# Attention over image columns on one core: probability halves transposed by DMA, and scores taken from f32 q and k

## The chip, the cores and the metric

One core of a Trainium2 chip runs the kernel. The metric is device time in microseconds from launch to end. TensorE (PE) multiplies matrices and writes to PSUM, VectorE (DVE), ScalarE (ACT) and GpSimd (POOL) work element by element, and SyncE (SP) issues transfers that run on 16 shared DMA engines. Each engine takes its own instructions in order, and semaphores tie the engines together.

## The reference

```python
# x: (16, 128, 256, 64) = (B, C, H, W), f32
n = group_norm(x, 32 groups, no affine, eps 1e-5)
q, k, v = (relu(w @ n + b) for wq, wk, wv)           # 1x1 convolutions over C
attn = softmax(einsum('bwhc,bwgc->bwhg', q, k) / sqrt(C), axis=-1)
out  = einsum('bwhg,bwgc->bwhc', attn, v)            # one 256 x 256 attention for each column w
x = x + relu(wfc @ out + bfc)
```

There are 16 x 64 = 1024 attentions of 256 x 256 with 128 channels.

## The kernel before

A sample of x (128 channels x 16384 positions, 8 MiB) stays whole in SBUF in `X[buf]`, two samples deep, and moves in 8 chunks of 1 MiB. The work on a sample is cut into 32 pairs of columns (PAIR = 2), so that one pair has 512 positions. There are 512 pairs in all, and every engine runs one `step(i, ...)` per pair, i being the pair; what is called a step here is that period. Inside one step the engines work on different pairs: xn three pairs ahead, q, k, v two ahead, wfc times v one ahead, scores and softmax of pair i, transposes and output one behind.

To keep precision at f16 speed, operands are split into an f16 high half and an f16 low half (the rest after the high half), and a product is three f16 matmuls: high with high, high with low, low with high. One step of PE is, in its order: eight 128 x 128 transposes of the probabilities of pair i - 1 into t_ps; the scores of pair i from q_hi, q_lo, k_hi, k_lo (12 matmuls of 256 columns, written by `product` at L218); v, q and k of pair i + 2 (9 matmuls of 512 columns, L218); wfc times v in f32 (L268; 4 in the code, 8 in the trace); and the output u_ps of pair i - 1 (12 matmuls of 256 columns, L218). ACT makes xn, x_hi, q and q_hi, k_hi, the exponentials (L320), fv_hi and pT_hi (L302, out of PSUM). DVE makes row maxima, k, v, fv_lo, pT_lo (L493, out of PSUM), the result (L474) and the statistics of the next sample. POOL makes q_lo (L373), k_lo (L376), x_lo (L387) and multiplies the probabilities by the reciprocal sums (L381).

Of a finished sample, POOL issues one accumulating transfer per step that adds x from memory to the result in SBUF (`add_x`, L364), in steps p = 2 to 9 of the next sample. SP does nothing but chunks: it waits until chunk c is added, stores it (L189), waits for the store to land, loads the chunk of two samples on (L195), and goes to the next chunk. Nothing else is issued by SP in the loops. DVE needs the loaded chunks later in the sample, for statistics.

Of the kernel before, what the change touches and what calls it, by code (L numbers as in the profile page):

```python
# [28 lines left out]
PAIR = 2  # L29
CHUNKS = 8  # L30
LEAD = 3
GROUPS = 32
EPS = 1e-5


def build(nc, x, wq, bq, wk, bk, wv, bv, wfc, bfc, out):
# [17 lines left out]
    with ExitStack() as ctx:  # L54
# [16 lines left out]
        q_hi = [sb(f"q_hi{n}", [C, PAIR, H], F16) for n in range(2)]  # L71
        q_lo = [sb(f"q_lo{n}", [C, PAIR, H], F16) for n in range(2)]
        k_hi = [sb(f"k_hi{n}", [C, PAIR, H], F16) for n in range(2)]
        k_lo = [sb(f"k_lo{n}", [C, PAIR, H], F16) for n in range(2)]
# [5 lines left out]
        pT_hi, pT_lo = (sb(name, [128, PAIR, HALVES, H], F16) for name in ("pT_hi", "pT_lo"))  # L80
# [24 lines left out]
        q_ps, k_ps, vf_ps, u_ps = bank("q_ps"), bank("k_ps"), bank("vf_ps"), bank("u_ps")  # L105
        q_hw, k_hw, v_hw = (t[:, :].rearrange("c (h w) -> c h w", w=PAIR) for t in (q_ps, k_ps, vf_ps))
        q_wh, k_wh, v_wh = (t[:, :].rearrange("c (h w) -> c w h", w=PAIR) for t in (q_ps, k_ps, vf_ps))
# [3 lines left out]
        t_ps = ctx.enter_context(nc.psum_tensor("t_ps", [128, PAIR, HALVES, H], F32))  # L111

# [12 lines left out]
        q_hi_done, q_lo_done, k_hi_done, k_lo_done = sem("q_hi_done"), sem("q_lo_done"), sem("k_hi_done"), sem("k_lo_done")  # L125
# [5 lines left out]
        t_in_psum = sem("t_in_psum")  # L131
        pT_hi_done, pT_lo_done = sem("pT_hi_done"), sem("pT_lo_done")
# [7 lines left out]
        def live(j):  # L140

            return not isinstance(j, int) or 0 <= j < N

# [31 lines left out]
        def _(sp):  # L175
# [16 lines left out]
            def load(s, buf, c):  # L192

                sp.wait_ge(stored[c], (s - 1) * 16)
# [3 lines left out]
            with sp.Fori(0, B - 3, 2) as s0:  # L198
                for buf in range(2):
                    s = s0 + buf  # L200
                    for c in range(CHUNKS):
                        sp.wait_ge(x_added[c], (s + 1) * 16)
                        store(s, buf, c)
                        load(s + 2, buf, c)
            for c in range(CHUNKS):
                sp.wait_ge(x_added[c], (B - 1) * 16)
                store(B - 2, 0, c)
# [7 lines left out]
        def _(pe):  # L215
# [9 lines left out]
            def step(i, par):  # L225
                nxt = 1 - par
                if live(i - 1):

                    wait(pe, pT_lo_done, i - 1)
                    for w in range(PAIR):  # L230
                        wait(pe, probs_done[w], i)
                        for a in range(HALVES):
                            for b in range(HALVES):
                                last = nc.tensor.transpose(t_ps[:, w, b, a * 128:(a + 1) * 128],  # L234
                                                           probs[nxt][w][:, a, b * 128:(b + 1) * 128], ident[:, :])
                    last.then_inc(t_in_psum, 1)
                if live(i):

                    wait(pe, q_lo_done, i + 1)
                    wait(pe, k_lo_done, i + 1)  # L240
# [9 lines left out]
                if live(i + 2):  # L250

                    wait(pe, x_lo_done, i + 3)
                    if not live(i):
                        wait(pe, v32_done, i + 2)
                    wait(pe, fv_lo_done, i + 1)
                    product(v_hw, qkv_passes(2, par)).then_inc(v_in_psum, 1)
                    wait(pe, q32_done, i + 2)
                    product(q_hw, qkv_passes(0, par)).then_inc(q_in_psum, 1)
                    wait(pe, k32_done, i + 2)
                    product(k_hw, qkv_passes(1, par)).then_inc(k_in_psum, 1)  # L260
                if live(i + 1):

                    wait(pe, v32_done, min(i + 3, N) if isinstance(i, int) else i + 3)
                    if not live(i + 2):
                        wait(pe, fv_lo_done, i + 1)
                    for t in range(PAIR * HALVES):
                        w, tok = t // HALVES, slice(t % HALVES * 128, (t % HALVES + 1) * 128)
                        last = nc.tensor.matmul(vf_ps[:, t * C:(t + 1) * C], v32[nxt][:, w, tok], wT[:, 3, :],  # L268
                                                start=True, stop=True)
                    last.then_inc(fv_in_psum, 1)  # L270
                if live(i - 1):

                    wait(pe, fv_lo_done, i)
                    wait(pe, y_done, i - 1)
                    wait(pe, pT_lo_done, i)
                    for w in range(PAIR):
                        last = product(u_ps[:, w * H:(w + 1) * H],
                                       [(values[nxt][:, w * HALVES + b, :], pT[:, w, b, :]) for b in range(HALVES)
                                        for values, pT in ((fv_hi, pT_hi), (fv_lo, pT_hi), (fv_hi, pT_lo))])
# [8 lines left out]
            steps(pe, step, -2, N)  # L288

        @block.scalar  # L290
        def _(act):
            def step(i, par, buf, p, s):
                nxt = 1 - par
                if live(i):
                    wait(act, fv_in_psum, i + 1)
                    wait(act, u_in_psum, i - 1)
                    nc.scalar.activation(fv_hi[par][:, :, :].rearrange("p t c -> p (t c)"), vf_ps[:, :],
                                         ACT.Copy).then_inc(fv_hi_done, 1)
                if live(i - 1):
                    wait(act, u_in_psum, i - 1)  # L300
                    wait(act, t_in_psum, i)
                    nc.scalar.activation(pT_hi[:, :, :, :].rearrange("p w b h -> p (w b h)"),  # L302
                                         t_ps[:, :, :, :].rearrange("p w b h -> p (w b h)"),
                                         ACT.Copy).then_inc(pT_hi_done, 1)
                if live(i + LEAD):
                    ahead = isinstance(p, int) and p + LEAD >= PAIRS
                    col = (p + LEAD - PAIRS if ahead else p + LEAD) * PAIR
                    xb = 1 - buf if ahead else buf
                    if isinstance(p, int) and p + LEAD in (0, PAIRS):
                        wait(act, shift_done, s + 2 if ahead else 1)  # L310
                    wait(act, x_lo_done, i + 2)
                    nc.scalar.activation(xn[nxt][:, :, :], Xhw[xb][:, :, bass.ds(col, PAIR)], ACT.Identity,  # L312
                                         bias=shift[xb][:, :], scale=rstd[xb][:, :]).then_inc(xn_done, 1)
                if live(i):
                    for w in range(PAIR):
                        wait(act, max_done[w], i + 1)
                        wait(act, t_in_psum, i - 1)
# [5 lines left out]
                if live(i + 3):  # L323
                    wait(act, xn_done, i + 4)
                    wait(act, k_in_psum, i + 2)
                    nc.scalar.activation(x_hi[nxt][:, :, :], xn[nxt][:, :, :], ACT.Copy).then_inc(x_hi_done, 1)  # L326
                if live(i + 2):
                    wait(act, q_in_psum, i + 3)
                    wait(act, q_lo_done, i + 2)
                    nc.scalar.activation(q32[:, :, :], q_wh, ACT.Relu, bias=bq_scaled[:, :],  # L330
                                         scale=SCALE).then_inc(q32_done, 1)
                    wait(act, q32_done, i + 3)
                    wait(act, s_in_psum[1], i + 1)
                    nc.scalar.activation(q_hi[par][:, :, :], q32[:, :, :], ACT.Copy).then_inc(q_hi_done, 1)  # L334
                    wait(act, k32_done, i + 3)
                    nc.scalar.activation(k_hi[par][:, :, :], k32[:, :, :], ACT.Copy).then_inc(k_hi_done, 1)  # L336

            def sample(s, buf, loads):
# [3 lines left out]
                with act.Fori(2, PAIRS - LEAD - 1, 2) as p:  # L342
                    step(base + p, 0, buf, p, s)
                    step(base + p + 1, 1, buf, p + 1, s)
                for p in range(PAIRS - LEAD - 1, PAIRS):
# [8 lines left out]
        def _(pool):  # L354
# [11 lines left out]

            def step(i, par, buf, p, s):
                nxt = 1 - par
                if isinstance(p, int) and p == 28 and not (isinstance(s, int) and s == B - 1):
# [198 lines left out]
```

## Time and profile before

| | |
|---|---|
| runs shown | 3503.32 us median of 3 (3497.75 to 3504.47) |
| the profiled execution | 3500.32 us, its span 3498.5 us |
| PE busy | 95% |
| ACT, DVE, POOL busy | 92%, 90%, 83% |
| mean granted TensorE clock | 0.996 |
| DMA engines, share of the span | about 40%, in bursts, one burst per sample |

The page gives busy times per engine, the chain of work that ended last, and groups of instructions. A matmul's own duration (mean ns) is longer than the distance from it to the next, because matmuls are pipelined: what a matmul costs PE is read from the starts in the timeline. Busy DMA time is the time that packets took, as a share of 16 engines.

### The profile page before, as it was taken

The page shows a single profiled execution, that of the slowest core. Times are in us where ns is not written, and L with a number is a line of the kernel's source. Part 1 is how long each engine was busy: PE and PEld are TensorE (multiplying, and loading weights), DVE is VectorE, ACT ScalarE, POOL GpSimd, SP SyncE. Part 2 cuts the span into 40 slices and gives each one's busy share as a digit, 9 for nine tenths or more (in the row PEclk, how much of TensorE's full clock was granted, in tenths as well). Part 3 has the DMA queues.
Part 4 walks back from the last instruction along what each step waited for, and adds up shares of the span by engine and source line. Part 5 has one row for each costly group of instructions (what it writes and reads, how often), then busy time and mean ns, then how long its engine had stood idle before and what let it go on. Part 6 is the DMA issues. An engine that isn't in the chain of part 4 may idle for free.

```text
span 3498.5 us, 80655 instructions
## 1 busy us (share of the span) xinstructions
PE 3339.7 (95%) x25092; PEld 2597.2 (74%) x25092; DVE 3142.1 (90%) x5380; ACT 3234.7 (92%) x7682; POOL 2900.0 (83%) x2718
## 2 busy tenths in 40 slices
PE   5999999999999999999999999999999999999996
PEld 4777777777777777777777777777777777777774
DVE  6998989899898998989989899898999989899885
ACT  5999999999999999999999999999999999999995
POOL 4888888888988888888888888888888888888874
PEclk9999999999999999999999999999999999999998
DMA  4007236081550906418073270723608155090602
GB/s 196 0 0 207 82 93 195 1 234 55 123 165 10 251 28 153 135 36 253 0 185 103 65 223 0 210 78 94 195 0 235 53 124 165 12 251 25 161 31 96
DMA packets 55413, 395.54 MB, mean 113 GB/s; under 512 B 6656, under 2 KB 7168, under 8 KB 7168
## 3 DMA queue, kind: packets, MB, share of 16 engines
q1 hardware_dynamic: 38016, 268.72, 21.5%
q0 software_dynamic: 17280, 125.84, 18.1%
q14 instruction: 114, 0.93, 0.1%
q8 instruction: 3, 0.05, 0.0%
HBM read 260.31 MB, written 134.22 MB: 113 GB/s over the span
## 4 chain that ended last, share of the span: by engine, by line
PE 65%; DMA 20%; DVE 6%; issue 4%; ACT 2%; POOL 1%; SPq 0%; ACTq 0%; DVEq 0%; POOLq 0%
PE u_ps L218 16%; DMA out_x<-x_sample 12%; PE s_ps L218 11%; PE vf_ps L268 9%; PE t_ps L234 9%; DMA x_sample<-in_x 7%; PE vf_ps L218 7%; PE k_ps L218 7%; PE q_ps L218 7%; DVE fv_lo L477 1%; DVE pieces L417 1%; ACT probs_w L320 1%; DVE pT_lo L493 1%; DVE u_ps L469 1%; ACT xn L312 0%
## 5 line engine op out<-in xcount | busy, mean ns | idle before, releaser
L381 POOL TENSOR_TENSOR probs_w<-probs_w,rsum_w 128x512 f32<-128x512 f32 x1024 | 1064.6, 1040 | 527.8 <-DVE rsum_w L459 514.3
L320 ACT ACTIVATE probs_w<-s_ps,negmax_w 128x256 f32<-128x256 f32 x2048 | 937.5, 473 | 47.2 <-DVE negmax_w L482 47.0
L482 DVE TENSOR_REDUCE negmax_w<-s_ps 128x2 f32<-128x512 f32 x1024 | 684.0, 690 | 29.5 <-PE s_ps L218 2.2
L302 ACT ACTIVATE pT_hi<-t_ps 128x1024 f16<-128x1024 f32 x512 | 523.8, 1023 | 123.9 <-PE t_ps L234 123.9
L373 POOL TENSOR_TENSOR q_lo<-q,q_hi 128x512 f16<-128x512 f32 x512 | 628.4, 1227 | 3.0 <-ACT q_hi L334 2.9
L376 POOL TENSOR_TENSOR k_lo<-k,k_hi 128x512 f16<-128x512 f32 x512 | 627.3, 1225 | 0.2 <-ACT k_hi L336 0.2
L493 DVE TENSOR_TENSOR pT_lo<-t_ps,pT_hi 128x1024 f16<-128x1024 f32 x512 | 616.4, 1204 | 0.7 <-ACT pT_hi L302 0.7
L218 PE MATMUL u_ps<-pT_hi,fv_hi 128*128 128x256 f16 x2048 | 557.2, 272 | 44.1 <-DVE pT_lo L493 7.4
L387 POOL TENSOR_TENSOR x_lo<-xn,x_hi 128x512 f16<-128x512 f32 x512 | 596.0, 1164 | 2.1 <-ACT x_hi L326 2.1
L268 PEld LDWEIGHTS vf_ps<-wT,v 128*128 128x128 f32 x4096 | 537.0, 191 | 74.6 <-DVE v L487 11.5
L218 PE MATMUL u_ps<-pT_lo,fv_hi 128*128 128x256 f16 x2048 | 558.6, 273 | 0.0
L218 PE MATMUL s_ps<-k_hi,q_lo 128*128 128x256 f16 x2048 | 558.2, 273 | 0.0
L218 PE MATMUL s_ps<-k_hi,q_hi 128*128 128x256 f16 x2048 | 558.2, 273 | 0.0
L218 PE MATMUL s_ps<-k_lo,q_hi 128*128 128x256 f16 x2048 | 558.2, 273 | 0.0
L218 PE MATMUL u_ps<-pT_hi,fv_lo 128*128 128x256 f16 x2048 | 558.1, 273 | 0.0
L268 PE MATMUL vf_ps<-wT,v 128*128 128x128 f32 x4096 | 539.8, 275 | 0.1
L234 PE MATMUL t_ps<-ident,probs_w 128*128 128x128 f32 x4096 | 531.3, 273 | 0.3 <-POOL probs_w L381 0.3
L474 DVE TENSOR_SCALAR x_sample<-u_ps,b_raw 128x512 f32<-128x512 f32 x480 | 357.0, 744 | 178.4 <-PE u_ps L218 164.2
L234 PEld LDWEIGHTS t_ps<-ident,probs_w 128*128 128x128 f32 x4096 | 464.1, 141 | 6.5 <-POOL probs_w L381 0.6
L312 ACT ACTIVATE xn<-x_sample,shift,rstd 128x512 f32 (+1 forms) x512 | 422.8, 826 | 26.4 <-POOL shift L359 26.4
L320 ACT ACTIVATION_READ_ACCUMULATOR probs_w<-s_ps,negmax_w 128x1 f32 x2048 | 425.5, 208 | 0.0
L487 DVE TENSOR_SCALAR v<-vf_ps,b_raw 128x512 f32<-128x512 f32 x512 | 383.8, 750 | 5.8 <-PE vf_ps L218 5.8
(63 smaller groups left out, 6482.5 us busy)
## 6 DMA issues: line engine op xcount, KB each, us to landing
x_sample<-in_x SPq DMA_DIRECT2D x128, 1024.0 KB, 6.4
out_x<-x_sample SPq DMA_DIRECT2D x128, 1024.0 KB, 8.5
x_sample<-in_x POOLq DMA_DIRECT2D x120, 1024.0 KB, 11.6
w_raw<-in_L_conv_wq SPq DMA_DIRECT2D x1, 64.0 KB, 4.5
w_raw<-in_L_conv_wk SPq DMA_DIRECT2D x1, 64.0 KB, 4.2
w_raw<-in_L_conv_wv SPq DMA_DIRECT2D x1, 64.0 KB, 4.0
w_raw<-in_L_conv_wfc SPq DMA_DIRECT2D x1, 64.0 KB, 3.7
b_raw<-in_L_conv_bq SPq DMA_DIRECT2D x1, 0.5 KB, 3.4
```

The lines of the kernel that those rows point to most:

```text
L218: last = nc.tensor.matmul(psum, stationary, moving, start=(n == 0), stop=(n == len(pairs) - 1))
L234: last = nc.tensor.transpose(t_ps[:, w, b, a * 128:(a + 1) * 128], probs[nxt][w][:, a, b * 128:(b + 1) * 128], ident[:, :])
L268: last = nc.tensor.matmul(vf_ps[:, t * C:(t + 1) * C], v32[nxt][:, w, tok], wT[:, 3, :], start=True, stop=True)
L302: nc.scalar.activation(pT_hi[:, :, :, :].rearrange("p w b h -> p (w b h)"), t_ps[:, :, :, :].rearrange("p w b h -> p (w b h)"), ACT.Copy). ...
L312: nc.scalar.activation(xn[nxt][:, :, :], Xhw[xb][:, :, bass.ds(col, PAIR)], ACT.Identity, bias=shift[xb][:, :], scale=rstd[xb][:, :]).then ...
L320: last = nc.scalar.activation(probs[par][w][:, a, :], s_ps[w][:, a * H:(a + 1) * H], ACT.Exp, bias=negmax[w][:, a:a + 1], accum_out=sums[w ...
L373: nc.gpsimd.tensor_tensor(q_lo[nxt][:, :, :], q32[:, :, :], q_hi[nxt][:, :, :], ALU.subtract).then_inc(q_lo_done, 1)
L376: nc.gpsimd.tensor_tensor(k_lo[nxt][:, :, :], k32[:, :, :], k_hi[nxt][:, :, :], ALU.subtract).then_inc(k_lo_done, 1)
L381: nc.gpsimd.tensor_tensor(probs[par][w][:, :, :], probs[par][w][:, :, :], rsum[w][:, :].rearrange("p (a o) -> p a o", o=1).to_broadcast([1 ...
L387: nc.gpsimd.tensor_tensor(x_lo[nxt][:, :, :], xn[nxt][:, :, :], x_hi[nxt][:, :, :], ALU.subtract).then_inc(x_lo_done, 1)
L482: nc.vector.tensor_reduce(negmax[w][:, :], s_ps[w][:, :].rearrange("p (a g) -> p a g", g=H), AX.X, ALU.max, negate=True).then_inc(max_done ...
L493: nc.vector.tensor_tensor(pT_lo[:, :, :, :].rearrange("p w b h -> p (w b h)"), t_ps[:, :, :, :].rearrange("p w b h -> p (w b h)"), pT_hi[: ...
```

## The change

The eight PE transposes, their PSUM tile t_ps, and the two passes that read it (pT_hi on ACT, pT_lo on DVE) go. In their place ACT writes the f16 high halves of the probabilities (`high_half`) and POOL the low halves (`low_half`), both in SBUF, into one tile p16 of 128 x 2048 f16, and SP issues one transposing transfer per step from p16 to pT (512 KB, both halves, both columns of the pair). The split of q and k into halves goes: the scores are 4 matmuls in the code with f32 operands. PE consumes pT one step later than before (`live(i - 2)`), and DVE writes the result one step later. q, k, v are made one pair ahead instead of two. PE's order in a step becomes scores, q, k, wfc times v, v, output. POOL's adds are in steps p = 3 to 10 (ADD), and SP, which now runs step by step, takes up the store of chunk c in step 6 + c (STORE) and its load in step 8 + c (LOAD), each behind a wait of its own (`hold`), in one instruction stream with the transposes.

```diff
-LEAD = 3
+LEAD = 2
+ADD, STORE, LOAD = 3, 6, 8
...
-        pT_hi, pT_lo = (sb(name, [128, PAIR, HALVES, H], F16) for name in ("pT_hi", "pT_lo"))
+        p16 = [sb(f"p16_{n}", [128, 2, PAIR, HALVES, H], F16) for n in range(2)]
+        pT = [sb(f"pT{n}", [128, 2, PAIR, HALVES, HALVES, 128], F16) for n in range(2)]
...
+            def hold(semaphore, value):
+                wait(sp, semaphore, value)
+                sp.sem_inc(turn, 1)
+
+            def step(i, par, buf, p, s):
+                nxt = 1 - par
+                if live(i - 1):
+
+                    hold(u_in_psum, i - 2)
+                    hold(p_hi_done, 2 * i)
+                    hold(p_lo_done, 2 * i)
+                    sp.dma_start_transpose(pT[nxt][:, :, :, :, :, :].rearrange("p n w a b h -> p (n w a b) h"),
+                                           p16[nxt][:, :, :, :, :].rearrange("p n w a h -> p (n w a h)")).then_inc(pT_in[nxt], 16)
+                if isinstance(s, int) and (s == 0 or s == B):
+                    return
+
+                if STORE <= p < STORE + CHUNKS:
+                    hold(x_added[p - STORE], s * 16)
+                    store(s - 1, 1 - buf, p - STORE)
+                if LOAD <= p < LOAD + CHUNKS and not (isinstance(s, int) and s == B - 1):
+                    hold(stored[p - LOAD], s * 16)
+                    load(s + 1, 1 - buf, p - LOAD)
...
-                    for w in range(PAIR):
-                        wait(pe, probs_done[w], i)
-                        for a in range(HALVES):
-                            for b in range(HALVES):
-                                last = nc.tensor.transpose(t_ps[:, w, b, a * 128:(a + 1) * 128],
-                                                           probs[nxt][w][:, a, b * 128:(b + 1) * 128], ident[:, :])
-                    last.then_inc(t_in_psum, 1)
...
                         for a in range(HALVES):
-                            rows = slice(a * 128, (a + 1) * 128)
-                            last = product(s_ps[w][:, a * H:(a + 1) * H],
-                                           [(q_hi[par][:, w, rows], k_hi[par][:, w, :]),
-                                            (q_hi[par][:, w, rows], k_lo[par][:, w, :]),
-                                            (q_lo[par][:, w, rows], k_hi[par][:, w, :])])
+                            last = nc.tensor.matmul(s_ps[w][:, a * H:(a + 1) * H], q32[:, w, a * 128:(a + 1) * 128],
+                                                    k32[:, w, :], start=True, stop=True)
...
+                if live(i - 2):
+
+                    wait(pe, fv_lo_done, i - 1)
+                    wait(pe, y_done, i - 2)
+                    wait(pe, pT_in[par], transposes(i - 2, par))
                     for w in range(PAIR):
                         last = product(u_ps[:, w * H:(w + 1) * H],
...
+            def high_half(i, par, w):
+
+                wait(act, probs_done[w], i + 1)
+                wait(act, pT_in[par], transposes(i - 2, par))
+                nc.scalar.activation(p16[par][:, 0, w, :, :], probs[par][w][:, :, :], ACT.Copy).then_inc(p_hi_done, 1)
...
+            def low_half(i, par, w):
+
+                wait(pool, p_hi_done, 2 * i + w + 1)
+                wait(pool, pT_in[par], transposes(i - 2, par))
+                nc.gpsimd.tensor_tensor(p16[par][:, 1, w, :, :], probs[par][w][:, :, :], p16[par][:, 0, w, :, :],
+                                        ALU.subtract).then_inc(p_lo_done, 1)
...
-                if live(i + 1):
-                    wait(pool, q_hi_done, i + 2)
-                    nc.gpsimd.tensor_tensor(q_lo[nxt][:, :, :], q32[:, :, :], q_hi[nxt][:, :, :],
-                                            ALU.subtract).then_inc(q_lo_done, 1)
-                    wait(pool, k_hi_done, i + 2)
-                    nc.gpsimd.tensor_tensor(k_lo[nxt][:, :, :], k32[:, :, :], k_hi[nxt][:, :, :],
-                                            ALU.subtract).then_inc(k_lo_done, 1)
+                if live(i - 1):
+                    low_half(i - 1, nxt, 0)
+                    low_half(i - 1, nxt, 1)
...
-                        nc.scalar.activation(q_hi[par][:, :, :], q32[:, :, :], ACT.Copy).then_inc(q_hi_done, 1)
-                        nc.scalar.activation(k_hi[par][:, :, :], k32[:, :, :], ACT.Copy).then_inc(k_hi_done, 1)
```

## Rows read from the trace of the kernel before

**Rows 1.** The page, busy time of each engine over the whole span.

```profile
PE 3339.7 (95%) x25092; PEld 2597.2 (74%) x25092; DVE 3142.1 (90%) x5380; ACT 3234.7 (92%) x7682; POOL 2900.0 (83%) x2718
```

**Rows 2.** The page, the chain that ended last, by engine.

```profile
PE 65%; DMA 20%; DVE 6%; issue 4%; ACT 2%; POOL 1%; SPq 0%; ACTq 0%; DVEq 0%; POOLq 0%
```

**Rows 3.** Timeline of PE, one step without transfers: start, duration, line, operation, count.

```profile
1524.16 0.27 PE L218 MATMUL s_ps<-k_hi,q_hi 128*128 128x256 f16 x1
...
1525.47 0.38 PE L218 MATMUL vf_ps<-x_hi,wT_hi 128*128 128x512 f16 x1
1525.69 0.38 PE L218 MATMUL vf_ps<-x_hi,wT_lo 128*128 128x512 f16 x1
...
1527.41 1.05 PE L268 MATMUL vf_ps<-wT,v 128*128 128x128 f32 x8
1528.54 0.27 PE L218 MATMUL u_ps<-pT_hi,fv_hi 128*128 128x256 f16 x1
...
1529.85 1.04 PE L234 MATMUL t_ps<-ident,probs_w 128*128 128x128 f32 x8
1530.72 0.27 PE L218 MATMUL s_ps<-k_hi,q_hi 128*128 128x256 f16 x1
```

**Rows 4.** Groups by line and shape: count, busy us, mean ns of one, idle before.

```profile
L302 ACT ACTIVATE pT_hi<-t_ps 128x1024 f16<-128x1024 f32 x512 | 523.8, 1023 | 123.9 <-PE t_ps L234 123.9
L334 ACT ACTIVATE q_hi<-q 128x512 f16<-128x512 f32 x512 | 323.0, 631 | 16.3
L336 ACT ACTIVATE k_hi<-k 128x512 f16<-128x512 f32 x512 | 314.4, 614 | 0.7 <-DVE k L502 0.7
L326 ACT ACTIVATE x_hi<-xn 128x512 f16<-128x512 f32 x512 | 329.2, 643 | 0.1
L493 DVE TENSOR_TENSOR pT_lo<-t_ps,pT_hi 128x1024 f16<-128x1024 f32 x512 | 616.4, 1204 | 0.7 <-ACT pT_hi L302 0.7
L373 POOL TENSOR_TENSOR q_lo<-q,q_hi 128x512 f16<-128x512 f32 x512 | 628.4, 1227 | 3.0 <-ACT q_hi L334 2.9
L376 POOL TENSOR_TENSOR k_lo<-k,k_hi 128x512 f16<-128x512 f32 x512 | 627.3, 1225 | 0.2 <-ACT k_hi L336 0.2
```

**Rows 5.** Timelines of ACT and POOL in the same step: the last exponentials, one probability product.

```profile
1527.77 0.21 ACT L320 ACTIVATION_READ_ACCUMULATOR probs_w<-s_ps,negmax_w 128x1 f32 x1
1528.54 1.04 POOL L381 TENSOR_TENSOR probs_w<-probs_w,rsum_w 128x512 f32<-128x512 f32 x1 [0.15 <-DVE rsum_w L459]
```

**Rows 6.** Transfers between 1568 and 1616 us: queue, packets, MB, share; then issues and median landing.

```profile
q0 software_dynamic: 977, 7.09, 71.9%
q1 hardware_dynamic: 769, 5.64, 30.0%
x_sample<-in_x POOLq DMA_DIRECT2D x6, 1024.0 KB, 12.2
out_x<-x_sample SPq DMA_DIRECT2D x3, 1024.0 KB, 16.5
```

**Rows 7.** The page, DMA queues over the span, and one of the small issues at its start.

```profile
q1 hardware_dynamic: 38016, 268.72, 21.5%
q0 software_dynamic: 17280, 125.84, 18.1%
b_raw<-in_L_conv_bq SPq DMA_DIRECT2D x1, 0.5 KB, 3.4
```

**Rows 8.** SP's instructions from 1556 us: its queue in one sample.

```profile
1566.42 0.34 SPq L189 DMA_DIRECT2D out_x<-x_sample  x1
1575.45 0.34 SPq L195 DMA_DIRECT2D x_sample<-in_x  x1
1575.98 0.35 SPq L189 DMA_DIRECT2D out_x<-x_sample  x1
1592.59 0.34 SPq L195 DMA_DIRECT2D x_sample<-in_x  x1
```

**Rows 9.** Whose wait SP's own queue is in, over the span: us in total, times, longest.

```profile
SPq L195 <- DMA out_x<-x_sample: 1162.1, 112, 18.1
```

More of the change, by code:

```diff
@@ L192, in load, with blocks, transposed, sample @@
             def load(s, buf, c):
-                sp.wait_ge(stored[c], (s - 1) * 16)
                 sp.dma_start(X[buf][:, c * CHUNK:(c + 1) * CHUNK],
                              x_dram[s, :, c * CHUNK:(c + 1) * CHUNK]).then_inc(loaded[buf][c], 16)
[L198 to L207, printed above, removed]
+            def blocks(tile):
+                return tile.rearrange("p w a h -> p (w a h)")
+            def transposed(tile):
+                return tile.rearrange("p w a b h -> p (w a b) h")
+            def hold(semaphore, value):
[17 more added lines that the diff above has]
+                    load(s + 1, 1 - buf, p - LOAD)
+            def sample(s, buf, loads):
+                for p in range(PAIRS):
+                    step(s * PAIRS + p, p % 2, buf, p, s)
+            samples(sp, step, sample, N)
             sp.wait_ge(y_done, N)
@@ L250, in step @@
[L250 to L260, printed above, removed]
@@ L276, in step @@
                     for w in range(PAIR):
                         last = product(u_ps[:, w * H:(w + 1) * H],
-                                       [(values[nxt][:, w * HALVES + b, :], pT[:, w, b, :]) for b in range(HALVES)
-                                        for values, pT in ((fv_hi, pT_hi), (fv_lo, pT_hi), (fv_hi, pT_lo))])
+                                       [(values[par][:, w * HALVES + b, :], pT[par][:, half, w, :, b, :])
+                                        for b in range(HALVES)
+                                        for values, half in ((fv_hi, 0), (fv_lo, 0), (fv_hi, 1))])
@@ L287, in _ @@
             pe.wait_ge(wT_done, 3)
-            steps(pe, step, -2, N)
+            steps(pe, step, -1, N + 1)
         @block.scalar
         def _(act):
+            def high_half(i, par, w):
+                wait(act, probs_done[w], i + 1)
+                wait(act, pT_in[par], transposes(i - 2, par))
+                nc.scalar.activation(p16[par][:, 0, w, :, :], probs[par][w][:, :, :], ACT.Copy).then_inc(p_hi_done, 1)
             def step(i, par, buf, p, s):
                 nxt = 1 - par
[L294 to L298, printed above, removed]
-                if live(i - 1):
[L300 to L307, printed above, removed]
@@ L308, in step @@
+                if live(i - 1):
+                    high_half(i - 1, nxt, 1)
+                if live(i + 2):
+                    ahead = isinstance(p, int) and p + 2 >= PAIRS
+                    col = (p + 2 - PAIRS if ahead else p + 2) * PAIR
                     xb = 1 - buf if ahead else buf
-                    if isinstance(p, int) and p + LEAD in (0, PAIRS):
+                    if isinstance(p, int) and p + 2 in (0, PAIRS):
                         wait(act, shift_done, s + 2 if ahead else 1)
-                    wait(act, x_lo_done, i + 2)
@@ L410, in _ @@
             normaliser(0, 0)
-            samples(pool, step, sample, N - 1)
+            samples(pool, step, sample, N)
         @block.vector
@@ L503, in step, with statistics_of @@
+                if live(i - 1):
+                    wait(dve, fv_hi_done, i)
+                    nc.vector.tensor_tensor(fv_lo[nxt][:, :, :].rearrange("p t c -> p (t c)"), fv_ps[:, :],
+                                            fv_hi[nxt][:, :, :].rearrange("p t c -> p (t c)"),
+                                            ALU.subtract).then_inc(fv_lo_done, 1)
+                if statistic:
+                    statistic(s + 1, 1 - buf)
+            def statistics_of(measured, buf, loads):
                 for n in measured:
@@ L544, in _ @@
                 part(0, 0)
-            samples(dve, step, sample, N + 1)
+            samples(dve, step, sample, N + 2)
 _INS = ["x", "L0_conv_wq", "L0_conv_bq", "L0_conv_wk", "L0_conv_bk", "L0_conv_wv", "L0_conv_bv",
```

153 lines of the change are left out of this document (73 added, 80 removed).

## The prediction

> **What bounds the kernel now.** I read the engines' busy time first [rows 1]: PE is busy for 95% of the span, ACT for 92%, DVE for 90%, so all are close and PE is first. The chain that ended last [rows 2] gives PE 65% and DMA 20%; that DMA share is the burst of chunk transfers which runs beside PE, so I took a step without transfers to see what sets the pace. In it [rows 3] the scores start at 1524.16 and the next step's scores at 1530.72: 6.56 us a step, without a gap on PE. The same rows give the costs by starts: the 12 score matmuls 1525.47 - 1524.16 = 1.31 us; a 512-column f16 matmul 0.215 us, so nine of them 1.94; wfc times v 1.13; u 1.31; the eight transposes 0.87. Sum 6.56. So PE bounds the quiet steps. 512 x 6.56 = 3359; the profiled span is 3498.5, so 140 us lie elsewhere: start, end, and bubbles in the steps around a new sample.
>
> The other resource that matters is the DMA engines. Over the span they are busy for 18.1 + 21.5 = 40% [rows 7], but not evenly: between 1568 and 1616 us they are at 102% [rows 6]. They are full there, and nothing suffers, since only chunks wait for chunks.
>
> **The change on PE.** The transposes leave: -0.87 us a step. The scores become f32. The trace shows f32 matmuls of 128 columns only: 4 in the code are 8 in the trace, in 1.13 us, 0.14 each [rows 3], and an f32 transpose of 128 columns costs 0.87 / 8 = 0.109, the same as an f16 matmul of 256 columns (1.31 / 12). So an f32 pass takes twice the time per column, and there are two passes. A score matmul of 256 columns is then 2 x 0.215 = 0.43 us, four of them 1.72, against 1.31: +0.41 (if the 0.03 by which each wfc pass exceeds 0.109 is paid too, +0.65). Net on PE: -0.46, bounded by -0.22. New quiet step 6.10 us.
>
> **The change on the other engines.** ACT loses pT_hi, q_hi and k_hi and gains two high halves of 128x512, priced as x_hi [rows 4]: (3234.7 - 523.8 - 323.0 - 314.4 + 2 x 329.2) / 512 = 5.34 us a step. DVE loses pT_lo: (3142.1 - 616.4) / 512 = 4.93. POOL swaps q_lo and k_lo for two low halves of the same size [rows 4]: it stays at 2900 / 512 = 5.66. None reaches 6.10. POOL has 0.4 us to spare, and ACT's wait for POOL (high half behind the probability product) costs nothing while the pipeline is two steps deep: counted from the start of the scores, the exponentials of pair j end at 3.8 [rows 5], POOL's second product ends at about 5.4, the high half at 6.1, the low half at 7.3. SP issues the transfer there. PE wants it for u of j in step j + 2, which begins at 12.2, behind 1.72 + 1.29 + 1.13 + 0.65 = 4.8 us of other matmuls: at 17.0. So a transfer may take 9.7 us to land before a quiet step grows.
>
> **The new transfer.** 512 KB a step, 512 times, have no row. Call T the time of all 16 engines that it takes. Bound from below: plain 1 MiB transfers cost, in the full stretch, 30.0% of 48 us for 5.64 MB, 2.7 us per MiB [rows 6], so 1.35 us for 512 KB. Bound from above by the dearest row: accumulating transfers cost 71.9% of 48 us for 7.09 MB, 5.1 us per MiB, so 2.6 us for 512 KB. Below the lower end I see nothing, since every byte still passes the same engines; above the upper one it may well lie, because a transpose cuts rows into small pieces, and no row shows that. I take 2.6. Landing adds about 3 us, as the 0.5 KB transfer shows with 3.4 [rows 7]: 6 us, under the 9.7. In quiet steps it is hidden.
>
> The Trainium skill ("Advanced Engine Details and Errata", X-Bar Transpose (TRN2)) has transposing DMAs as fast as regular ones, 350 to 400 GB/s; an estimate by that page is 1.4 us for 512 KB, the lower end, and its sum would be near 3530. "DMA: Bandwidth & Descriptors", Latency and other measured facts, gives an effective 261 GB/s; the estimate is 2.0 us and the sum 3630. No run here shows either yet.
>
> **Where it isn't hidden.** The transposes stand in one queue with stores and loads, and share the engines with the adds, which fill them already [rows 6]. Take the stretch from the first add (POOL, step 3) to the point where SP waits for stored[7] (step 15). SP can't pass that wait, and issue the next transpose, before the engines have done: 8 adds, 8 x 5.1 = 40.8; 8 stores and the 5 loads queued ahead of the last store, 13 x 2.7 = 35.1; 11 transposes, 28.6; and the landing, about 3. Sum 107.6 us. Twelve steps of 6.10 give 73.2. The rest, 34.4 us, is spent waiting: SP's hold stops the transposes, pT_in is late, PE stands before u, and with it everything, POOL's next add too. Before, the same store waits (up to 18.1 us, 1162 in all [rows 8, 9]) held back no one. They are now longer than the two steps, 12.2 us, from store to hold. T = 1.35 gives 20.7 us.
>
> **Sum.** 512 x 6.10 = 3123. Of the 140 us I keep start and end and drop the bubbles of about 3.6 us in each of 15 samples, which the stall covers: 86. Stalls: 15 x 34.4 = 516. Span 3725, and 2 us around it as in the profiled execution (3500.3 for 3498.5), 3727; the median of the runs shown is 3 us over the profiled one: 3730. With T = 1.35 it is 3522; with the f32 scores at their upper price the quiet steps grow and the stall shrinks, within 30 us.
>
> **Rivals.** First, the stretch absorbs the transfers (the other side). The bursts are not bound by the engines: busy time there is packets waiting for each other, and the adds are paced by something else. For it: early in a burst one add alone lands long after the engines could have moved it. Then stalls fall to nearly 2 us a sample: 3123 + 86 + 30 + 5 = 3245. It decides by the stall: under (3498 - 3209) / 15 = 19 us a sample the change wins. Against it: 102% busy and a landing of 16.5 us for stores [rows 6].
>
> Second, the transfer is dearer than any row, T of 3 to 6.1. The stall is 20.7 + 11 (T - 1.35): for T = 4, 50 us, 3960; at T = 6.1 the engines are full all the time, a sample takes 8 x 5.1 + 16 x 2.7 + 32 x 6.1 = 279 us, 4470 in all.
>
> Third, the transfer is handled block by block, 16 blocks of 128 x 128 after each other. SP's issue of one transfer takes 0.34 us [rows 8], 16 of them 5.4; if a block also pays its own trip, about 1.3 us or more (under half of the 3.4 of a small transfer), T is over 20 us and each step is that long: 512 x 21 = 10,800. The Trainium skill ("VectorE: DVE Perf Modes", The three transpose paths) lists 1309 ns for a 128x128 block by DMA, which read as a rate gives the same; its text of 90% of DMA bandwidth speaks against that reading.
>
> Fourth, PE's gain isn't seen: the chain ACT, POOL, ACT, POOL, SP adds a wait each step, or POOL (0.4 us to spare, less where it writes adds) becomes the bound; a quiet step stays at 6.6, and if the bursts cost little, the time is 3500.
>
> **How the numbers follow.** Forecast (T up to 3, stalls of 16 to 39 us, 3450 to 3800): 0.46. Dearer transfer (3800 to 4480): 0.26. Block by block (above): 0.10. Absorbed: 0.12. No gain on PE: 0.06. The range 3430 to 4480 leaves out about 0.2. A measurement can tell 0.2%, 7 us, from no change. Faster by more: 0.12, with 0.05 from the forecast's low end and 0.02 from the fourth, 0.19. Within: 0.04. Slower: 0.77.
>
> **What would show it.** PE: 8 score passes 0.215 us apart, a quiet step of 6.1. DMA queue 1 grows by 512 x T: at 2.6 us its share is 21.5% x 3498 + 1331, some 56% of 3727. Waits: PE u_ps on the transposing transfer (pT), over 400 us, all in steps 6 to 16 of a sample; SP on stored and x_added beside it. After idle time of several us the granted clock may sink in the stretch. I am wrong if DMA is under 70% busy in the bursts, or if u waits in quiet steps.

## The result, and the profile after

| | before | after |
|---|---|---|
| time, median | 3502.45 us (4 runs, 3497.75 to 3504.47) | 4546.63 us (4 runs, 4470.41 to 4607.68) |
| ratio | | 1.282, 95% interval 1.273 to 1.290 |
| the profiled execution | 3500.32, span 3498.5 | 4470.41, span 4468.7 |
| mean granted TensorE clock | 0.996 | 0.867 |

The medians are of all four runs; of those after, two (4588.09 and 4607.68) fell in a slower state, so the ratio and its interval are of the other two. The kernel is 28% slower. Forecast was 3730, with 3430 to 4480 as the range: the direction was right, the size far off. Below, the changed kernel is always its profiled execution, 4470.41 us.

The page after, with engine busy times (against [rows 1]), the DMA queues ([rows 7]) and the chain ([rows 2]):

```profile
PE 3220.8 (72%) x18948; PEld 2380.2 (53%) x18948; DVE 2636.1 (59%) x4868; ACT 2807.0 (63%) x7170; POOL 2886.6 (65%) x2718
...
q1 hardware_dynamic: 1102976, 537.22, 61.8%
q0 software_dynamic: 17280, 125.84, 21.2%
...
SPq 30%; PE 29%; DMA 16%; issue 8%; POOL 7%; ACT 5%; DVE 4%; POOLq 0%; ACTq 0%; DVEq 0%
SPq L216 27%; DMA pT<-p 16%; PE s_ps L259 9%; PE u_ps L243 7%; PE fv_ps L275 4%; PE q_ps L243 3%; PE k_ps L243 3%; PE v_ps L243 3%; POOL p L381 3%; POOL probs_w L403 3%; ACT probs_w L332 3%; SPq L192 2%; POOL x_lo L393 1%; SPq L196 1%; DVE negmax_w L492 1%
```

Every engine has less work than before, PE by 119 us and DVE by 506, and none is busy for more than 72%. The chain was 65% PE and now is 30% SP's queue, nearly all at L216, the line of the transposing transfer. The waits say the same thing (who waited for whom, total, times, longest):

```profile
PE u_ps L243 <- DMA pT<-p: 1130.4, 119, 38.5
DVE x_sample L488 <- PE u_ps L243: 1126.7, 115, 39.8
ACT p L308 <- DMA pT<-p: 1089.8, 116, 37.7
```

That is 119 waits in 512 steps, up to 38.5 us each. Landings, from issue to the last byte, were 4.3 us in the median but up to 51.4 for transposes, and 21.1 in the median for adds (the first line is of transposes: count, and SP's time in one in ns, least, median and most; the last is of adds):

```profile
L216 SPq DMA_TRANSPOSE pT<-p x512: 1317/1922/33940, 48.8 to 4438.2; - x171
DMA to landing us min/median/max: 4.2/4.3/51.4
...
DMA to landing us min/median/max: 8.8/21.1/45.0
```

Quiet steps don't wait. The timeline of PE in one, as in [rows 3]:

```profile
1581.76 1.89 PE L259 MATMUL s_ps<-k,q 128*128 128x256 f32 x8
1583.49 0.38 PE L243 MATMUL q_ps<-x_hi,wT_hi 128*128 128x512 f16 x1
...
1584.79 1.05 PE L275 MATMUL fv_ps<-wT,v 128*128 128x128 f32 x8
1585.68 0.38 PE L243 MATMUL v_ps<-x_hi,wT_hi 128*128 128x512 f16 x1
...
1587.64 1.89 PE L259 MATMUL s_ps<-k,q 128*128 128x256 f32 x8
```

A quiet step is 1587.64 - 1581.76 = 5.88 us, against 6.56 before. So the part of the change that was meant to free PE did, and 512 x 5.88 = 3011. With 86 for start and end, as in the prediction, the rest of the span is 4468.7 - 3011 - 86 = 1372 us, 91 for each of 15 samples.

SP's instructions in one sample show where they are (start, duration, line, count):

```profile
1658.28 53.21 SPq L216 DMA_TRANSPOSE pT<-p  x3
1711.82 0.35 SPq L192 DMA_DIRECT2D out_x<-x_sample  x1
1716.65 5.37 SPq L216 DMA_TRANSPOSE pT<-p  x1
...
1723.86 20.07 SPq L216 DMA_TRANSPOSE pT<-p  x1
1744.17 4.04 SPq L192 DMA_DIRECT2D out_x<-x_sample  x1
...
1764.02 18.97 SPq L216 DMA_TRANSPOSE pT<-p  x1
...
1784.57 6.53 SPq L216 DMA_TRANSPOSE pT<-p  x1
```

The first add of the sample was issued by POOL at 1659.29. From there three transposes in a row hold SP for 53.21 us, and later single ones for 20.07 and 18.97; once the adds are through, one with a store and a load beside it takes 6.5. What SP waits for in between is other engines, which stand for pT themselves, and never a store or an add that has to land (L207 is the wait of `hold`; these are all its entries, in us in total, times, longest):

```profile
SPq L207 <- PE u_ps L243: 731.8, 309, 10.0
SPq L207 <- POOL p L381: 610.7, 351, 3.9
SPq L207 <- ACT p L308: 208.6, 138, 26.6
```

So SP isn't stopped by its holds on chunks: it sits in the transposing instruction itself. What the DMA engines moved in three stretches, only transposes (1550 to 1600), a transpose beside adds and no other chunk (1672 to 1696), and transposes beside stores and loads (1496 to 1528). Columns of a queue are packets, MB, share of 16 engines; of an issue, count and median us to landing:

```profile
DMA packets 18619, 4.71 MB, mean 94 GB/s; under 512 B 18617, under 2 KB 18617, under 8 KB 18617
q1 hardware_dynamic: 18617, 4.69, 49.7%
pT<-p SPq DMA_TRANSPOSE x9, 4.3
...
DMA packets 891, 1.26 MB, mean 53 GB/s; under 512 B 760, under 2 KB 760, under 8 KB 760
q1 hardware_dynamic: 746, 0.19, 61.2%
q0 software_dynamic: 145, 1.07, 48.8%
pT<-p SPq DMA_TRANSPOSE x1, 47.4
...
DMA packets 9467, 10.45 MB, mean 326 GB/s; under 512 B 8448, under 2 KB 8448, under 8 KB 8448
q1 hardware_dynamic: 9466, 10.44, 106.8%
pT<-p SPq DMA_TRANSPOSE x5, 8.7
```

A transpose alone costs 49.7% x 50 / 9 = 2.76 us of the 16 engines. Beside adds, both kinds together move 1.26 MB in 24 us, 53 GB/s, and the engines count as busy for 110%. In such a stretch busy doesn't mean moving: packets are held. A transposing packet takes 49.7% x 50 x 16 / 18,617 = 0.021 us of an engine alone and 61.2% x 24 x 16 / 746 = 0.315 us here, on average.

Three theories were set against each other. P: a transposing and an accumulating transfer in flight together hold each other up. Q: any transfer of POOL's queue does that. V: the engines are only full, by volume.

### The profile page after: what moved, and what is told of

Its sections match the earlier page's. It is cut to its first block, busy times and chain, and to the rows that moved or that the text cites. A ratio compares the mean times of both kernels' runs of the same rounds, so it can differ in the third digit from the quotient of the medians.

```text
span 4468.7 us, 72128 instructions
## 1 busy us (share of the span) xinstructions
PE 3220.8 (72%) x18948; PEld 2380.2 (53%) x18948; DVE 2636.1 (59%) x4868; ACT 2807.0 (63%) x7170; POOL 2886.6 (65%) x2718
## 3 DMA queue, kind: packets, MB, share of 16 engines
q1 hardware_dynamic: 1102976, 537.22, 61.8%
## 4 chain that ended last, share of the span: by engine, by line
SPq 30%; PE 29%; DMA 16%; issue 8%; POOL 7%; ACT 5%; DVE 4%; POOLq 0%; ACTq 0%; DVEq 0%
SPq L216 27%; DMA pT<-p 16%; PE s_ps L259 9%; PE u_ps L243 7%; PE fv_ps L275 4%; PE q_ps L243 3%; PE k_ps L243 3%; PE v_ps L243 3%; POOL p L381 3%; POOL probs_w L403 3%; ACT probs_w L332 3%; SPq L192 2%; POOL x_lo L393 1%; SPq L196 1%; DVE negmax_w L492 1%
## 5 line engine op out<-in xcount | busy, mean ns | idle before, releaser
L381 POOL TENSOR_TENSOR p<-probs_w,p 128x512 f16<-128x512 f32 x1024 | 1170.1, 1169 | 1163.7 <-ACT p L308 1141.2
L243 PE MATMUL u_ps<-pT,fv_hi 128*128 128x256 f16 x4096 | 838.7, 292 | 1132.9 <-DMA pT<-p 1130.4
L308 ACT ACTIVATE p<-probs_w 128x512 f16<-128x512 f32 x1024 | 627.6, 638 | 1173.6 <-DMA pT<-p 1089.8
L243 PEld LDWEIGHTS u_ps<-pT,fv_hi 128*128 128x128 f16 x4096 | 425.0, 104 | 1309.9 <-issue 637.2
L259 PE MATMUL s_ps<-k,q 128*128 128x256 f32 x4096 | 1060.5, 405 | 53.1 <-ACT q L338 52.3
L259 PEld LDWEIGHTS s_ps<-k,q 128*128 128x128 f32 x4096 | 803.0, 207 | 181.8 <-ACT q L338 70.3
L243 PE MATMUL u_ps<-pT,fv_lo 128*128 128x256 f16 x2048 | 598.2, 292 | 0.0
L275 PEld LDWEIGHTS fv_ps<-wT,v 128*128 128x128 f32 x4096 | 537.9, 192 | 76.0 <-issue 2.8
L275 PE MATMUL fv_ps<-wT,v 128*128 128x128 f32 x4096 | 539.8, 275 | 2.0 <-DVE fv_lo L511 2.0
L500 DVE TENSOR_SCALAR k<-k_ps,b_raw 128x512 f32<-128x512 f32 x512 | 384.2, 750 | 30.5 <-PE k_ps L243 22.6
## 6 DMA issues: line engine op xcount, KB each, us to landing
x_sample<-in_x POOLq DMA_DIRECT2D x120, 1024.0 KB, 21.1
```

The lines of the kernel that those rows point to most:

```text
L243: last = nc.tensor.matmul(psum, stationary, moving, start=(n == 0), stop=(n == len(pairs) - 1))
L259: last = nc.tensor.matmul(s_ps[w][:, a * H:(a + 1) * H], q32[:, w, a * 128:(a + 1) * 128], k32[:, w, :], start=True, stop=True)
L275: last = nc.tensor.matmul(fv_ps[:, t * C:(t + 1) * C], v32[nxt][:, w, tok], wT[:, 3, :], start=True, stop=True)
L308: nc.scalar.activation(p16[par][:, 0, w, :, :], probs[par][w][:, :, :], ACT.Copy).then_inc(p_hi_done, 1)
L381: nc.gpsimd.tensor_tensor(p16[par][:, 1, w, :, :], probs[par][w][:, :, :], p16[par][:, 0, w, :, :], ALU.subtract).then_inc(p_lo_done, 1)
L500: nc.vector.tensor_scalar(k32[:, :, :], k_wh, b_raw[:, 1:2], 0.0, ALU.add, ALU.max).then_inc(k32_done, 1)
```

## The experiments

All are edits of the changed kernel, but for the last one.

**e1, plain loads in place of the adds.**

```diff
-                nc.gpsimd.dma_start(X[buf][...], x_dram[...],
-                                    accum_op=ALU.add).then_inc(x_added[c], 16)
+                nc.gpsimd.dma_start(X[buf][...], x_dram[...]).then_inc(x_added[c], 16)
```

> The chunk transfers of POOL lose the accumulation and become plain loads of x of the same size on the same queue (left out: x isn't added to the result, it overwrites it). Theory P, the pair of a transposing and an ACCUMULATING transfer in flight blocks both: the long transposes (up to 51 us to landing) go, a store-and-load step stays at 8.1 us as in the changed kernel, and the time falls to 3500 to 3800. Rival Q, any transfer of POOL's queue beside a transpose does it: the transposes stay at tens of us, time 4300 to 4600. Rival V, only the volume counts: 120 adds of 5.1 us become 2.7 us of engine time each, 288 us less, time near 4200.

Measured: 3787 us (one run), 684 less. The longest landing of a transpose falls from 51.4 to 31.0 us, POOL's median from 21.1 to 9.0:

```profile
PE u_ps L243 <- DMA pT<-p: 522.4, 85, 23.6
...
DMA to landing us min/median/max: 4.2/4.3/31.0
...
x_sample<-in_x POOLq DMA_DIRECT2D x120, 1024.0 KB, 9.0
```

The time is in P's range, at its upper end. P alone isn't all, though: it had said that long transposes go, and 37 of over 20 us remain, as Q had it. Those all have chunks of SP beside them as well. With nothing beside them but plain loads of POOL's queue, 45 transposes land in 6.5 us at most. So plain chunks of POOL's queue hold transposes up too, but only in a fuller stretch, and less than accumulating ones.

**e2, a plain copy in place of the transpose.**

```diff
-                    sp.dma_start_transpose(pT[nxt][...].rearrange("p n w a b h -> p (n w a b) h"),
-                                           p16[nxt][...].rearrange("p n w a h -> p (n w a h)")).then_inc(pT_in[nxt], 16)
+                    sp.dma_start(pT[nxt][...].rearrange("p n w a b h -> p (n w a b h)"),
+                                 p16[nxt][...].rearrange("p n w a h -> p (n w a h)")).then_inc(pT_in[nxt], 16)
```

> The transposing transfer becomes a plain copy of the same 512 KB from p16 to pT on the same queue, with the same waits (left out: the probabilities aren't transposed, so the output is not the attention). Accumulating adds stay. Theory P: plain copies don't block adds, landing stays under 15 us, and the time is that of full engines in the burst, 3300 to 3650. Rival V, volume: the copy still moves 512 KB a step, so the bursts still cost tens of us per sample, time over 4000.

Measured: 3496 us (one run), 975 less, with the same bytes, adds and waits.

```profile
q1 hardware_dynamic: 111744, 537.18, 37.8%
pT<-p SPq DMA_DIRECT2D x512, 512.0 KB, 2.9
...
PE u_ps L243 <- DMA pT<-p: 258.2, 73, 12.0
```

The same 537 MB go in 111,744 packets, not 1,102,976, and no wait of PE for pT exceeds 12 us. V falls, also if it is counted in engine time: 11 transfers a sample at 1.35 in place of 2.76 us are 15 x 11 x 1.41 = 233 us, not 975. One part of what was expected missed: copies land in up to 23.7 us, not under 15, where stores and loads stand before them. By spans, (3493.8 - 3011 - 86) / 15 = 26 us a sample are left; the sum of the prediction gives 20.7 for a copy at T = 1.35. So with plain copies beside adds, engine times do add up, to within some us a sample.

**e3, no adds.**

```diff
-                    hold(x_added[p - STORE], s * 16)
+                    hold(y_done, s * PAIRS)
...
-                    add_x(s - 1, 1 - buf, p - ADD)
+                    pass
```

> POOL issues no adds, SP's stores wait for the last result of the sample in place of the add (left out: x isn't added to the result in 15 of 16 samples). Theory P: all stalls over 7 us to landing go; 512 steps of 5.87 us = 3005, start and end 86, and 8 steps per sample with a store, a load and a transpose at 8.1 us, 15 x 8 x 2.2 = 264: 3355, between 3300 and 3420. Rival S, transposes are also slow by themselves or beside plain stores and loads when SP's sequencer is held: over 3600. Rival V: the adds' 120 x 5.1 = 612 us go from 4470: 3860.

Measured: 3310 us (one run). No transpose lands later than 9.6 us:

```profile
L216 SPq DMA_TRANSPOSE pT<-p x512: 1317/1842/6772, 49.0 to 3277.6; - x171
DMA to landing us min/median/max: 4.2/4.3/9.6
```

By spans, (3308.1 - 3011 - 86) / 15 = 14 us a sample remain, most of them from the steps of 8.0 us in which a store and a load stand beside a transpose. There are six of those in a sample (8 to 13), not the eight of the expectation: 6 x 2.1 = 13. The adds' presence is worth 91 - 14 = 77 us a sample; their own engine time is 41.

**e4, the additions on DVE.** The condition at the result's step is dropped so that every sample takes the path of the last one; the rest as e3.

```diff
-                    if isinstance(s, int) and (s == B or s == B - 1 and not behind):
+                    if True:
...
-                        wait(dve, relu_done, i - 2 - (B - 1) * PAIRS)
+                        wait(dve, relu_done, i - 2)
```

> The adds leave the DMA engines: DVE adds x to the result in every sample, as both kernels do in the last one (bias and relu in PSUM, then one addition into SBUF), one DVE instruction of 0.7 us more a step; SP's stores wait for the last result. The whole computation is done. Theory P: as without adds, plus DVE: (2636 / 512 = 5.15) + 0.7 = 5.85 us a step on average, but 6.4 in the 16 steps with two pieces of statistics, 16 x 0.5 x 15 = 120 us more where these aren't the DMA-bound ones: 3350 to 3500, at most equal to the kernel before. Rival V: near 3900. A DVE that becomes the bound everywhere would give over 3550.

Measured: 3400.43 us median, ratio 0.9705, interval 0.9689 to 0.9721. Nothing is left out here, and it is 3% faster than the kernel before.

**e5, the chunks spread as well.**

```diff
-ADD, STORE, LOAD = 3, 6, 8
+ADD, STORE, LOAD = 3, 4, 7
...
-                if STORE <= p < STORE + CHUNKS:
+                if p in range(STORE, STORE + 2 * CHUNKS, 2):
                     hold(y_done, s * PAIRS)
-                    store(s - 1, 1 - buf, p - STORE)
+                    store(s - 1, 1 - buf, (p - STORE) // 2)
```

and the same for the loads.

> The kernel with the additions on DVE, and the chunks spread: the store of chunk c in step 4 + 2c, its load in step 7 + 2c, so one 1 MiB transfer beside each transpose and not two. If those steps are bound by the engines (2.7 + 2.7 + 2.7 = 8.1 us), they fall to 5.4 us of engine time, under the 5.87 of PE, and up to 15 x 8 x 2.2 = 264 us go, less what DVE keeps with its statistics: 3400 falls to 3200 to 3300. Rival: SP is held by a transpose beside any chunk (6.5 us), the steps stay near 8 us and twice as many have a chunk: 3400 to 3600.

Measured: 3275.38 us median, ratio 0.9343, interval 0.9328 to 0.9359: the best version, 6.6% faster than before. SP's queue, and the landing of transposes:

```profile
1490.34 1.77 SPq L216 DMA_TRANSPOSE pT<-p  x1
1492.82 0.47 SPq L196 DMA_DIRECT2D x_sample<-in_x  x1
1496.17 1.99 SPq L216 DMA_TRANSPOSE pT<-p  x1
...
DMA to landing us min/median/max: 4.2/4.3/5.6
```

With one chunk beside it a transpose holds SP for at most 2.8 us and lands within 5.6. The rival (SP held for 6.5) falls. PE is busy 95% again. Between 1504 and 1584 us DVE is busy 78.86 of 80 us: in the steps with two pieces of statistics it is now the bound, at about 6.15 us a step. (PE counts as busy for 79.66 there, but where PE sets the pace its step is 5.88.)

**e6, adds and transposes never together.**

```diff
+                if ADD < p <= ADD + CHUNKS and not (isinstance(s, int) and s in (0, B)):
+                    hold(x_added[p - ADD - 1], s * 16)
                 if live(i - 1):
...
+                    wait(pool, pT_in[nxt], transposes(i - 1, nxt))
                     add_x(s - 1, 1 - buf, p - ADD)
```

> The changed kernel with adds and transposes never in flight together: POOL issues the add of a step only after that step's transpose has landed, and SP the next transpose only after the add has. Theory P, being in flight together is what stretches them: the longest landing of a transpose falls from 51 to under 15 us and the adds' median from 21 to 9 to 13. The time stays high, since each of 8 steps now holds 4.3 + 9 to 12 us in a row: 15 x 8 x 8 to 10 us over 3300, 4100 to 4500. Rival: the stretch comes from queues or from SP's sequencer, and long landings of over 20 us remain.

Measured: 4251 us (one run). The landings (min, median, max of the transpose; median of the add):

```profile
DMA to landing us min/median/max: 4.2/4.3/9.5
...
x_sample<-in_x POOLq DMA_DIRECT2D x120, 1024.0 KB, 8.1
```

The longest transpose goes from 51.4 to 9.5 us and the add from 21.1 to 8.1, with the same transfers on the same queues. It is being in flight together that stretches both. The waits in a row cost most of what they save: (4249.8 - 3011 - 86) / 15 = 77 us a sample are left, against 91. A part of it goes with PE's clock: PE counts as busy for 3377.1 us, 301 more than in e3 for the same 18,948 instructions, at a mean granted clock of 0.896 against 0.986.

**e7, half the transpose.**

```diff
-                    sp.dma_start_transpose(pT[nxt][:, :, :, :, :, :].rearrange("p n w a b h -> p (n w a b) h"),
-                                           p16[nxt][:, :, :, :, :].rearrange("p n w a h -> p (n w a h)")).then_inc(pT_in[nxt], 16)
+                    sp.dma_start_transpose(pT[nxt][:, 0, :, :, :, :].rearrange("p w a b h -> p (w a b) h"),
+                                           p16[nxt][:, 0, :, :, :].rearrange("p w a h -> p (w a h)")).then_inc(pT_in[nxt], 16)
...
-                                        for values, half in ((fv_hi, 0), (fv_lo, 0), (fv_hi, 1))])
+                                        for values, half in ((fv_hi, 0), (fv_lo, 0), (fv_hi, 0))])
```

> Only the high halves are transposed, 256 KB a step; the third pass of the output reads the high half again (left out: the low halves of the probabilities). If the loss is paid per transposing packet while an add is in flight, the 1160 us between the changed kernel and the one without adds halve: 3280 + 580 = 3860, 3700 to 4000. If it is paid per add, whatever the transpose's size, it stays over 4200. By volume alone (Rival V) it would be 512 x 1.35 us of engine time less in the bursts at most, near 4200 as well.

Measured: 3843 us (one run); 3860 was expected if the loss is paid per transposing packet.

```profile
PE u_ps L243 <- DMA pT<-p: 581.8, 58, 32.2
...
DMA to landing us min/median/max: 3.0/3.1/47.6
```

A 256 KB transpose lands in 3.1 us alone and in up to 47.6 with an add and chunks of SP beside it. PE's waits for pT halve too (1130.4 to 581.8), while the adds stay the same, which speaks against a price per add. Two things limit this. The 3280 that the loss is counted from is an estimate, as no run has half transposes without adds, and half the transpose is half the packets and half the bytes, so the two aren't told apart. And the price isn't even per packet, as the next count shows.

**What was in flight with each transfer of pT.** Every one of the 512 transfers in four traces, sorted by what overlapped it between issue and landing; median and longest landing in us, and how many there are:

| | nothing else | POOL's only | SP's chunks only | both |
|---|---|---|---|---|
| changed kernel | 4.3, 5.7 (304) | 30.0, 46.5 (42) | 8.5, 9.6 (89) | 24.1, 51.4 (77) |
| e1, plain loads on POOL | 4.3, 5.9 (304) | 6.0, 6.5 (45) | 8.5, 9.2 (88) | 19.7, 31.0 (75) |
| e2, copy for transpose | 2.9, 3.7 (305) | 4.1, 6.8 (40) | 7.7, 10.6 (81) | 15.5, 23.7 (86) |
| e7, half the transpose | 3.1, 3.5 (305) | 3.9, 7.2 (38) | 7.2, 9.2 (84) | 20.8, 47.6 (85) |

The second column has nothing of SP but pT. There the full transpose and the add stretch each other without any chunk, but half a transpose and an add don't, and neither do a full transpose and a plain load. So P's pair is not enough by itself. What tells the first case from the others is how much the engines are asked for in a step of 5.88 us, an estimate from the engine times above: 5.1 + 2.8 = 7.9 us in the changed kernel, but 5.1 + 1.4 = 6.5 in e7 and e2, and 2.7 + 2.8 = 5.5 in e1. But asking for too much isn't enough either: in e3 a transpose, a store and a load ask for 8.1 us, all from SP, and the steps take 8.0. That it takes both, a second queue beside the transposing one and clearly more than the engines can move, fits all four rows and e3; no run varied it alone.

**e8, the kernel before with f32 scores alone.**

```diff
...
-                            last = product(s_ps[w][:, a * H:(a + 1) * H],
-                                           [(q_hi[par][:, w, rows], k_hi[par][:, w, :]),
-                                            (q_hi[par][:, w, rows], k_lo[par][:, w, :]),
-                                            (q_lo[par][:, w, rows], k_hi[par][:, w, :])])
+                            last = nc.tensor.matmul(s_ps[w][:, a * H:(a + 1) * H], q32[par][:, w, rows],
+                                                    k32[par][:, w, :], start=True, stop=True)
```

> The kernel before with one part of the change alone: scores from f32 q and k (two buffers each), no halves of q and k, PE transposes kept. By the prediction's price PE has 0.41 us more a step and stays the bound: 3502 + 210 = 3710, 3680 to 3740, with POOL down to 3.2 us a step. If an f32 pass also pays 0.03 each, 3835. Rival: what PE gained elsewhere (wfc products at 0.89 in place of 1.13 us) comes with the order, not with this, and doesn't show here.

Measured: 3584.5 us median, ratio 1.0225, interval 1.0208 to 1.0242, less than the 3680 expected. PE's timeline:

```profile
1524.61 1.89 PE L245 MATMUL s_ps<-k,q 128*128 128x256 f32 x8
1526.34 0.38 PE L218 MATMUL vf_ps<-x_hi,wT_hi 128*128 128x512 f16 x1
...
1528.29 1.05 PE L266 MATMUL vf_ps<-wT,v 128*128 128x128 f32 x8
1530.59 1.04 PE L234 MATMUL t_ps<-ident,probs_w 128*128 128x128 f32 x8
1531.46 1.89 PE L245 MATMUL s_ps<-k,q 128*128 128x256 f32 x8
```

The scores take 1.73 us, the predicted 1.72. The step is 6.85 us and not 6.97, since the other f32 products take less here; and 512 x 6.85 = 3507 leaves 76 us of the span, where the kernel before had 140. PE had waited 54.3 us for DVE's fv_lo there (66 times) and doesn't here; that it is the lighter load of ACT and POOL that does this is argued, not shown. Both together are the missing 125 us. The rival missed as well: part of the gain at the wfc products (0.99 us in place of 1.13, with 0.89 in the changed kernel) comes here too, in the old order.

## Why the prediction was wrong

**Right: the bound and the quiet step.** PE was the bound, and its sum held: scores 1.73 against 1.72, transposes gone. The step came out at 5.88, not 6.10, because wfc times v takes 1585.68 - 1584.79 = 0.89 us there, not 1.13. The transfer was hidden in quiet steps as worked out.

**Right: T.** 2.76 us of engine time against the 2.6 taken, and a landing of 4.3 us against 6. 16 blocks of 128 x 128 land in those 4.3 us, so the third rival falls. The Trainium skill's 261 GB/s ("DMA: Bandwidth & Descriptors", Latency and other measured facts), an estimate of 2.0 us, was too fast here (512 KB in 2.76 us is 190 GB/s), and the 350 to 400 GB/s of its "Advanced Engine Details and Errata", X-Bar Transpose (TRN2), more so. Its 1309 ns for a 128x128 block ("VectorE: DVE Perf Modes", The three transpose paths) isn't a rate by this trace.

**Right: the place. Wrong: the way there.** The loss is in the steps with adds, and PE stands for pT. But the prediction had SP held by its wait for a store to land, and the transposes behind that. SP has no such wait in the loops (its list above): it sits in the issue of the transpose, 2507 us over the run against 1333 in e3. And 442 of the 1130 us of PE's waits, 22 to 38.5 in each of the 15 samples, fall between the first add and SP's first store, before any chunk of SP is in flight; the forecast had them all in steps 6 to 16. Neither of the two signs of being wrong appeared: the DMA engines were over 70% busy in the bursts, and quiet steps didn't wait.

**Wrong: the sum in that place.** The step that failed is "8 adds, 40.8; 13 plain, 35.1; 11 transposes, 28.6; landing 3", minus 73.2, for 34.4 us a sample. It took engine times to add up when transfers run together. They do so for copies (e2: 26 us measured, 20.7 by the sum). They don't for a transpose beside an add: 91 us a sample, of which the adds are 77, nearly twice the 41 us of engine time that they take beside plain transfers. The small errors in the terms don't explain it. The same sum with what was measured, T = 2.76 (1.37 for half, 1.35 kept for a copy) and 12 steps of 5.88, with the other terms kept, against the stall left by spans:

| us a sample | by the sum | measured | more |
|---|---|---|---|
| changed kernel | 39 | 91 | 53 |
| e1, plain loads (2.7 for 5.1) | 20 | 46 | 26 |
| e7, half the transpose | 23 | 50 | 26 |
| e2, copy | 23 | 26 | 3 |

The term that was put at nothing without a reason is the last column: what a transposing transfer and another queue's cost each other when they overlap. The row that I leaned on, 102% busy at 265 GB/s [rows 6], was of stores, loads and adds together, and no row of before had a transpose in it. I had bounded the transfer's own price from both sides, and never its price on its neighbour. No rival had it either: the second one made the transpose itself dearer, up to 4470 us, and the measured median lies above that with a transpose at the price forecast.

**Also missing:** after idle time the granted clock was 0.50 (for example 1672 to 1704 us) and 0.61 in the stretch after (1704 to 1712), so PE came back at the lower of its two levels, 1.2 GHz, for a while. The prediction named this and gave it no price. No run changes it alone, but its size can be estimated: for the same 18,948 instructions PE counts as busy for 3220.8 us here and 3075.8 in e3 (mean clocks 0.867 and 0.986). That is 145 us, so about 10 of the 77 us a sample.

**What stays open.** Why a transposing transfer and an accumulating one hold each other up isn't shown. The runs show that it takes both in flight (e2, e3, e6), that it is worse with an accumulating transfer than with a plain load on the same queue (e1, where the engines are also asked for less), and that the loss halves with half the transpose (e7). The packets say a little more. In the changed kernel 735 packets of adds took over 2 us each, up to 16.2, and so did 541 of SP's queue, up to 13.8; in the kernel before, in e3 and in e6 none did, and in e2 four. So single packets are stuck for many us; it isn't that all get somewhat slower (between 1672 and 1696 us the median add packet took 0.63 us, and the mean 1.29).

The Trainium skill ("DMA: Bandwidth & Descriptors", Queues, rings and completion order) has an engine alternate between queues packet by packet. If its packets are the profile's, an add, with some nine packets on each engine, would be through beside the first few of the transposing packets. The trace doesn't agree: 746 packets of the transpose's queue and 145 of the adds' were counted in 24 us, and an add took up to 45.0 us to land. The page lets a packet hold several descriptors, though, so this doesn't decide on the rule.

Three rivals weren't tried. Small packets as such: no run moved the 512 KB by plain copy in pieces of under 512 B. SP's way of feeding a transpose, which holds SP for as long as the engines are slow. And the queue: adds were always issued by POOL, transposes and chunks always by SP, so no run tells whether any second queue does this, or only POOL's.

## What to carry to other kernels

Before a new kind of transfer is put beside the present ones, ask what it does to each of them in flight, and not only what it costs itself; a busy share over 100% at 50 GB/s is the sign that they hold each other. A transposing DMA can take work from TensorE at 4.3 us of latency for 512 KB, if accumulating transfers, and chunks of another queue in a full stretch, stay away from it and at most one 1 MiB chunk is beside it. The redesign was worth 6.6% once the additions went to the engine that the redesign itself had relieved (e5). No run put the additions on DVE in the kernel before, where DVE was 90% busy, so the 6.6% is of all the changes together.

## What the hardware showed that was not expected

A transposing transfer of 512 KB is moved in about 2070 packets of under 512 B (18,617 for nine), and its issue holds SP's queue: 1.84 us in the median (e3), 6.5 us with a store and a load beside it, 33.9 us at most beside an add, where a plain 512 KB copy takes 0.46 (e2). Adds and a transpose in flight together moved 53 GB/s, transposes with stores and loads 326 GB/s. And f32 products of 128 columns took 0.14, 0.12 or 0.11 us each (1.13, 0.99 and 0.89 for eight). What sets this isn't shown: 1.13 (the kernel before) and 0.99 (e8) have the same matmuls before and after them on PE, so the order alone doesn't.
